# Last image of a hybrid convolution-attention block: six of its eight tiles go into the attention stage while the last two are still gathered

## What was changed

The last image's tiles are taken in two lots, `LATE`: tiles 0 to 5 and tiles 6 and 7. The first lot's `stage2_done` is signalled after the sums of tile 5, and projection, norm, parts and stacks of its 768 columns run around the attention of tile 6, on all three engines. Of a head's sixteen score steps nine need only the first lot (six of 128 queries by 512 keys, three of two query tiles by keys 512 to 767), seven need the second. The 36 early steps of the four heads are numbered 0 to 35, head by head; VectorE takes the maxima of steps 0 to 17 before the attention of tile 7, the others behind it, between the second lot's operations. The seven late steps of head 0 follow; those of heads 1 to 3 run inside the units of the head before, one for each of the first products (two at the first), and the row of maxima of the next head is made at the second product of a head's second unit and copied by ScalarE at the fifth, where it was made at the eighth and copied behind the unit. A tile's maxima are kept in three columns in place of two.

```diff
+LATE = ((0, T - 2), (T - 2, T))
+EARLY_STEPS, LATE_STEPS = T - 2 + (T - 2) // 2, 4 + (T - 2) // 2
 # ScalarE
+            def late_turn(p):
+                cols, n = late_columns(p)
+                act.wait_ge(s["o_transposed"], 3 + p + 1)
+                act.activation(tT[0:64, cols], turned_bank[p][0:64, 0:n], ACT.Copy).then_inc(s["oT_ready"], 1)
...
-                for t in (29, 30, 31):
-                    sampling(t)
+                sampling(29)
+                late_turn(0)
+                late_deviation(0)
+                late_parts(0)
+                sampling(30)
+                late_stacks(0)
+                sampling(31)
 
             def tail():
-                project(3)
-                stacks(3)
-                later_parts(3)
-                later_stacks(3)
+                late_turn(1)
+                late_deviation(1)
+                late_parts(1)
+                late_stacks(1)
+                keep_row(3, 0)
                 for u in range(UNITS):
-                    if u % 2 == 0:
-                        keep_row(3, u // 2)
-                    unit(3, u)
+                    unit(3, u, row=u // 2 + 1 if u % 2 and u < UNITS - 1 else None)
                 finish(3)
 # TensorE
-            SCORE_STEPS = [(0, 1), (2,), (3,), (4,), (5, 6), (7,), (8,), (9,), (10, 11), (12,), (13,), (14,), (15,)]
+            def late_score(n):
+                early = n < NH * EARLY_STEPS
+                h, i = divmod(n, EARLY_STEPS) if early else divmod(n - NH * EARLY_STEPS, LATE_STEPS)
...
+                if n >= 2:
+                    hold(pe, s["max_ready"], 3 * NH * 2 * T + n - 1, s["pe_mark"])
...
+                if early and i < last_tiles:
+                    products = [(i, 0, 512, 0)]
+                elif early:
+                    j = 2 * (i - last_tiles)
+                    products = [(j + k, 512, last_tiles * P, 256 * k) for k in range(2)]
+                elif i < 4:
+                    products = [(last_tiles + i // 2, 512 * (i % 2), 512 * (i % 2) + 512, 0)]
+                else:
+                    products = [(2 * (i - 4) + k, last_tiles * P, N, 256 * k) for k in range(2)]
...
+            def late_image():
+                A = NH * EARLY_STEPS
+                late_project(0)
+                keep_awake(3, 2)
+                late_output(0)
+                keep_awake(3, 8)
+                late_turn(0)
+                keep_awake(3, 3)
+                late_queries(0)
+                value_sums(30)
+                late_parts(0)
+                for h in range(NH):
+                    late_stack(0, h)
+                late_scores(0, 20)
+                late_project(1)
+                late_scores(20, 21)
+                late_output(1)
+                late_scores(21, 27)
+                late_turn(1)
+                late_scores(27, 29)
+                late_queries(1)
+                late_scores(29, 33)
+                late_parts(1)
+                late_stack(1, 0)
+                late_stack(1, 1)
+                late_scores(33, A + 3)
+                late_stack(1, 2)
+                late_scores(A + 3, A + 4)
+                late_stack(1, 3)
+                late_scores(A + 4, A + LATE_STEPS)
+                maxima_row(3, 0)
...
+            NEXT_SCORES = [(0, 1), (2,), (3,), (4,), (5,), (6,)] + [()] * 10
...
-                            for i in (SCORE_STEPS + [()] * 3)[hf * T + m]:
-                                scores(c, h + 1, i)
+                            for i in NEXT_SCORES[hf * T + m]:
+                                late_score(NH * EARLY_STEPS + (h + 1) * LATE_STEPS + i)
...
-                        if not apart and h < NH - 1 and (hf, m) == (1, T - 1):
+                        if not apart and h < NH - 1 and (hf, m) == (1, 1):
                             maxima_row(c, h + 1)
...
-            value_sums(30)
-            project(3)
-            stacks(3)
+            late_image()
 # VectorE
+            def late_maxima(first, end):
+                for n in range(first, end):
...
+                    dve.wait_ge(s["scores_ready"], 3 * NH * 2 * T + n + 1)
...
-                for t in (5, 6, 7):
-                    attend(3, t)
+                attend(3, 5)
+                finish_sum(3, 6)
                 dve.sem_inc(s["stage2_done"], 1)
+                late_mean(0)
+                late_variance(0)
+                late_scale(0)
+                attend(3, 6, summed=True)
+                late_parts(0, (0, 0))
+                for h in range(NH):
+                    late_keys(0, h)
+                late_maxima(0, 18)
+                attend(3, 7)
+                dve.sem_inc(s["stage2_done"], 1)
 
             def tail():
-                project(3)
-                stacks(3)
-                for h in range(NH):
-                    maxima(3, h)
+                A = NH * EARLY_STEPS
+                late_maxima(18, 21)
+                late_mean(1)
+                late_maxima(21, 23)
+                late_variance(1)
+                late_maxima(23, 25)
+                late_scale(1)
+                late_maxima(25, 30)
+                late_parts(1, (30, 31))
+                late_maxima(31, 33)
+                late_keys(1, 0)
+                late_keys(1, 1)
+                late_maxima(33, A + 4)
+                late_keys(1, 2)
+                late_keys(1, 3)
+                late_maxima(A + 4, A + LATE_STEPS)
+                late_row(0)
+                for h in range(1, NH):
+                    late_maxima(A + h * LATE_STEPS, A + (h + 1) * LATE_STEPS)
+                    late_row(h)
                 routed = route(3)
                 experts(3, *routed)
```

More of the change, by code:

```diff
@@ L227, in build @@
         kv_tokens = osum.rearrange("p (i c) -> p i c", i=T)
+        late_pmax = wide_nbr[:, 0:NH * T * 3].rearrange("p (h t k) -> p h t k", h=NH, t=T)
         wide_stage = stage.rearrange("p c n -> p (c n)")
@@ L261, in expert, with late_stack_bank, late_columns @@
             return expert_banks[t % len(expert_banks)]
+        turned_bank = [PA, PE]
+        late_q_bank, late_k_bank = [PA, PC[:, 0:512]], [PC, PC[:, 512:1024]]
+        def late_stack_bank(p, h, which):
+            if p == 0:
+                return (PA, PC)[which]
+            return ((PC[:, 0:512], PC[:, 512:1024]), (PD, PE))[h % 2][which]
+        def late_columns(p):
+            return slice(LATE[p][0] * P, LATE[p][1] * P), (LATE[p][1] - LATE[p][0]) * P
         names = """loaded loaded_c loaded_d zeroed steps0v steps0w xin_ready x_transposed stats_ready
@@ L548, in keep_row, with unit @@
                 act.activation(qs[KS:KS + 3, h * N:h * N + N], PA[KS:KS + 3, :], ACT.Copy).then_inc(s["row_kept"], 1)
-            def unit(c, u, t=None):
+            def unit(c, u, t=None, row=None):
                 for m in range(T):
@@ L553, in unit @@
                         sampling(t)
+                    if row is not None and m == 4:
+                        keep_row(c, row)
                     act.wait_ge(s["scoresT_ready"], c * (UNITS * T) + u * T + m + 1)
@@ L588, in heads, with late_deviation @@
                 finish(c)
+            def late_turn(p):
+                cols, n = late_columns(p)
+                act.wait_ge(s["o_transposed"], 3 + p + 1)
+                act.activation(tT[0:64, cols], turned_bank[p][0:64, 0:n], ACT.Copy).then_inc(s["oT_ready"], 1)
+            def late_deviation(p):
+                part = slice(*LATE[p])
+                act.wait_ge(s["sums1"], 3 * 2 + 2 * p + 1)
+                act.activation(sq[:, part], xc[:, part], ACT.Square).then_inc(s["sums1"], 1)
+                act.wait_ge(s["var1_ready"], 3 + p + 1)
+                act.activation(small[:, 96 + LATE[p][0]:96 + LATE[p][1]], small[:, 64 + LATE[p][0]:64 + LATE[p][1]],
+                               ACT.Sqrt).then_inc(s["std1_ready"], 1)
@@ new lines, in late_parts @@
+            def late_parts(p):
+                cols, n = late_columns(p)
+                act.wait_ge(s["tn_transposed"], 3 + p + 1)
+                act.activation(tT[0:64, cols], turned_bank[p][0:64, 0:n], ACT.Copy).then_inc(s["tT_ready"], 1)
+                act.wait_ge(s["q_done"], 3 + p + 1)
+                act.activation(qp[1][:, cols], late_q_bank[p][:, 0:n], ACT.Copy, scale=0.125)\
+                    .then_inc(s["parts1"], 1)
+                act.wait_ge(s["k_done"], 3 + p + 1)
+                act.activation(kp[1][:, cols], late_k_bank[p][:, 0:n], ACT.Copy).then_inc(s["parts1"], 1)
+                act.activation(qp[0][0:64, cols], late_q_bank[p][0:64, 0:n], ACT.Copy, scale=0.125)\
+                    .then_inc(s["parts1"], 1)
@@ new lines, in late_stacks @@
+            def late_stacks(p):
+                cols, n = late_columns(p)
+                act.wait_ge(s["parts2"], 3 * 4 + 4 * p + 1)
+                act.activation(qp[0][64:, cols], rq[64:, cols], ACT.Copy).then_inc(s["parts3"], 1)
+                act.activation(kp[0][0:64, cols], late_k_bank[p][0:64, 0:n], ACT.Copy).then_inc(s["parts1"], 1)
```

(171 more changed lines are left out.)

## What the kernel has to compute

```python
x = x + _L0_conv_ref(_gn(x), ...)            # deformable sampling, softmax over 9 taps, projection
t = _to_tokens(x)
t = t + _L1_attn_ref(_ln_t(t), ...)          # 1024 x 1024 scores for each of 4 heads
t = t + _L1_ffn_ref(_ln_t(t), ...)           # router, top 2 of 8 experts
x = _from_tokens(t, x)
```

## Baseline

| | before |
|---|---|
| time, median of 3 runs (range) | 1623.49 us (1621.16 to 1627.96) |
| profiled execution: time, span | 1622.58 us, 1620.8 us |
| busy: TensorE, VectorE, ScalarE, GpSimd | 68%, 54%, 28%, 64% |
| chain that ended last, by engine | GpSimd 47%, TensorE 19%, issue 18%, VectorE 12%, ScalarE 3%, DMA 2% |
| mean granted TensorE clock, share of full speed | 0.791 |
| last gather ends | about 1437 us |

### Its profile

How to read it: one execution, slowest core, us unless ns; L and a number is a source line. 1 busy time by engine, 2 the same in 40 slices (tenths; PEclk the granted TensorE clock), 3 DMA queues, 4 the chain that set the end, 5 groups by cost and what they waited for, 6 DMA issues and landing times.

```text
span 1620.8 us, 14795 instructions
## 1 busy us (share of the span) xinstructions
PE 1098.7 (68%) x5182; PEld 532.4 (33%) x5198; DVE 868.1 (54%) x1328; ACT 451.6 (28%) x719; POOL 1036.8 (64%) x1080
## 2 busy tenths in 40 slices
PE   3877977777639476666567767877567668307877
PEld 1535434443324342123333213433322214203213
DVE  5325567346553566553657653667565554635525
ACT  2323313223022033223033323221243221004551
POOL 7077777777777777777777777646777777730000
PEclk9977888977869767878577788788777778657797
DMA  4113222312222212211212121211211122200000
GB/s 143 64 49 117 56 59 56 118 53 59 62 53 85 88 50 56 56 55 53 60 54 54 56 56 53 57 41 48 59 52 53 55 54 56 60 28 1 0 1 7
DMA packets 69889, 90.63 MB, mean 56 GB/s; under 512 B 46400, under 2 KB 47424, under 8 KB 69568
## 3 DMA queue, kind: packets, MB, share of 16 engines
q0 software_dynamic: 33792, 69.27, 15.5%
q1 hardware_dynamic: 10880, 17.31, 3.1%
q10 hardware_dynamic: 25152, 3.15, 1.3%
HBM read 76.56 MB, written 13.11 MB: 55 GB/s over the span
## 4 chain that ended last, share of the span: by engine, by line
POOL 47%; PE 19%; issue 18%; DVE 12%; ACT 3%; DMA 2%; POOLq 0%; SPq 0%; ACTq 0%; DVEq 0%
POOL arena L359 47%; PE PB L950 2%; PE PA L830 2%; PE PB L844 1%; PE PC L991 1%; DVE arena L1251 1%; DVE arena L1254 1%; PE desk L711 1%; PE PA L929 1%; DVE arena L1272 1%; PE PD L818 1%; DVE arena L1394 1%; DVE arena L1215 1%; PE PE L818 1%; PE PA L744 1%
## 5 line engine op out<-in xcount | busy, mean ns | idle before, releaser
L359 POOL DMA_INDIRECT arena<-neighbourhoods,arena x1056 | 1006.9, 954 | 394.5 <-issue 366.7
L1333 DVE TENSOR_REDUCE pmax<-PA 128x1 f32<-128x512 f32 x256 | 166.6, 689 | 105.3 <-PE PA L929 105.2
L711 PE MATMUL desk<-arena,const 128*128 128x256 f32 x558 | 161.2, 421 | 84.1 <-DVE arena L1272 77.2
L991 PE MATMUL PC<-arena 99*128 99x512 bf16 x256 | 115.7, 502 | 105.6 <-ACT arena L555 86.7
L555 ACT ACTIVATE arena<-PC 128x512 f32<-128x512 f32 x256 | 142.6, 596 | 118.0 <-PE PC L991 117.0
L1251 DVE TENSOR_TENSOR arena<-arena,desk 128x2304 f32<-128x2304 f32 x32 | 81.7, 2554 | 137.1 <-DMA arena<-neighbourhoods,arena 135.4
L711 PEld LDWEIGHTS desk<-arena,const 128*128 128x128 f32 x558 | 117.2, 215 | 114.0 <-issue 95.0
L929 PE MATMUL PA<-arena 96*128 96x512 bf16 x256 | 100.9, 412 | 35.2 <-DVE pmax L1333 22.2
L1215 DVE TENSOR_TENSOR arena<-PA,arena 128x1024 f32<-128x1024 f32 x48 | 58.8, 1225 | 112.1 <-PE PC L830 102.2
L991 PEld LDWEIGHTS PC<-arena 99*128 99x128 bf16 x256 | 22.6, 101 | 235.3 <-issue 232.8
L950 PE MATMUL PB<-arena 128*32 128x512 f32 x512 | 90.7, 795 | 6.4 <-ACT ov L543 6.2
(11 more groups left out here) (245 smaller groups left out, 1547.8 us busy)
## 6 DMA issues: line engine op xcount, KB each, us to landing
arena<-neighbourhoods,arena POOLq DMA_INDIRECT x1056
neighbourhoods<-arena SPq DMA_DIRECT2D x8, 1280.0 KB
arena<-taps_in SPq DMA_DIRECT2D x1, 2768.0 KB, 11.8
whole_entries<-arena ACTq DMA_DIRECT2D x12, 128.0 KB, 2.5
arena<-whole_entries ACTq DMA_DIRECT2D x24, 64.0 KB, 2.5
const<-consts_in SPq DMA_DIRECT2D x1, 1084.0 KB, 9.4
y_out<-arena SPq DMA_DIRECT2D x4, 256.0 KB, 2.6
arena<-select_in SPq DMA_DIRECT2D x1, 768.0 KB, 13.2
```

What stands on the lines that cost most here:

```text
L359: pool.indirect_dma_start(out=nbr[:, h, j, :], out_offset=None, in_=tables[b], in_offset=bass.IndirectOffsetOnAxis(ap=slot[:, h, j:j + 1], ...
L711: last = pe.matmul(sdesk, cst("ident"), prod.rearrange("p (g j c) -> p g j c", g=G, j=K2)[:, :, k, :], start=(k == 0), stop=(k == K2 - 1))
L991: pe.matmul(t_bank[m % 2], ks[0:KS + 3, k:k + P], qs[0:KS + 3, q:q + 512], start=True, stop=True)\
L1333: V.tensor_reduce(pmax[:, i:i + 1], s_bank[i % 2], AX.X, ALU.max).then_inc(s["max_ready"], 1)
```

## On the chip

Change in run time: -1.0%.

| | before | after |
|---|---|---|
| time, median of 5 runs each (range) | 1624.9 us (1621.2 to 1628.0) | 1608.6 us (1601.9 to 1611.2) |
| ratio after / before, 95% interval | | 0.9896 (0.9868 to 0.9924) |
| profiled execution: time, span | 1622.58 us, 1620.8 us | 1601.91 us, 1600.1 us |

The kernel is faster by 1.0%, 16.3 us by the medians. The execution that was profiled is the fastest of the five, so its span differs by more, 20.7 us.

The account below looks back on a forecast made before the run. VectorE and the gathers were taken to alternate, with VectorE idling 21.7 us for tile 7's gather. First row 4 us earlier plus 7 us in the attention proper made 11 us off 1623.5: 1612.5 us, range 1604 to 1622.

Parts of the forecast that it names:

- the filled idle stretch: VectorE's 21.7 us idle for the gather of tile 7, which the change fills and more than fills.
- the first row: Copy of the last image's first row of maxima to come near 1496 us, 4 us earlier.
- the units: Attention proper: three heads with seven score steps each and the row sent mid-unit, 17.6 us each, gaining 7 us.
- Tile 7's delay: On VectorE, tile 7 starts near 1453 us, 13 to 14 us later than before, and ends near 1468.
- norm of six tiles: On VectorE after 1399.9 us, projection and norm of six tiles take 10 us.
- parts and stacks: On VectorE after 1399.9 us, behind tile 6's sums on TensorE at a low clock: 17 us.
- low clock: TensorE's clock at tile 6's sums, ahead of parts and stacks; taken as low within their 17 us.
- The second table load: Within tile 6's work after 1399.9 us, a second table load, included in its 12 to 13 us.
- the attention of tile 6: On VectorE after 1399.9 us, tile 6 takes 12 to 13 us with a second table load.
- the eighteen maxima: On VectorE ahead of tile 7: eighteen maxima at 0.65 to 0.8 us each, 13 us.
- From tile 7 to the first row: Behind tile 7: 25 maxima (17 us), the two tiles' own arithmetic and waits (about 8), the row (2 to 3).
- The other side: Stacks and scores 13 us later than estimated, all delaying tile 7: about 1626 us; chance of slower 0.08.

## Looking back

### Why the prediction was right, and where its sizes were off

The prediction said 11 us faster, 1612.5 us, with a range of 1604 to 1622. The measured median is 1608.6 us, 16.3 us below the kernel before, ratio 0.9896 (0.9868 to 0.9924). Direction and range were right, and so was the filled idle stretch. Both terms of its sum were too small, 4 us for the first row (8.6 measured) and 7 us for the units (12.3 measured), and the reason it gave for the second was incomplete. That the median still lies well inside the range is partly luck: in the profiled execution these terms make 20.9 us, which off the 1623.5 us it started from would be 1602.6, below the range. The timed medians, with up to 9 us of spread between runs of one kernel, gained 16.3.

**Main cause.** The gain comes from the early work on the first six tiles, above all the chain of projection, norm and stacks: it is done while tile 7 is gathered, on engines that stood idle (VectorE for 21.7 us, TensorE and ScalarE wholly from 1420 to 1440 us). With all score steps of heads 1 to 3 put back inside the units and the row of maxima back at its old place, so that of the change the early chain and head 0's nine early steps were left, the kernel took 1606.7 us (0.9871 of the kernel before), and its tail from tile 5's sums to the end was 202.0 us, against 200.7 with the whole change and 221.4 before. That is 19.4 of 20.7 us. The prediction had 7 of its 11 us come from the units, yet in this kernel they took 77.3 us, as long as before (77.0). No run takes head 0's nine steps apart from the chain; their maxima are 6.0 us of VectorE's time. Behind tile 7 the way to the first row's copy is 22.5 us in that kernel (1456.4 to 1478.9) where it was 46.1 before (1454.0 to 1500.1).

**The early score steps of the other heads gain nothing in all.** Against that kernel, doing nine steps of each of heads 1 to 3 ahead of the first row, with the row mid-unit, delays the first row by 11.8 us and shortens the units by 12.6. From 1436 to 1492 us VectorE is busy 48.2 of 55.7 us, so a maximum put there is paid, much as it is inside a unit.

**Tile 7's delay.** The prediction had tile 7 start 13 to 14 us later, near 1453, and end near 1468; it started 9.7 us later, at 1449.1, and ended at 1463.8. Mis-sized were the norm of six tiles (10 us said, 8.4 measured from 1399.8 to 1408.2) and parts and stacks (17 said, 14.2 measured from 1421.1 to 1435.3). The prediction took TensorE to be at a low clock there; the granted clock was 0.50, the 1.2 GHz level, only up to about 1425 us and 0.99 from then to 1437. The second table load was there, and the attention of tile 6 took 13.0 us as said. As the prediction had it, the eighteen maxima stood ahead of tile 7 (12.5 us, 13 said), but that delay cost nothing: with them taken behind tile 7, the row came 4.4 us later in the tail and not earlier, because VectorE then idled 4.75 us for the gather and had the same work after it (one trace each; by time the two kernels are equal, 0.9895 and 0.9896).

**From tile 7 to the first row.** 28 us were said (25 maxima, the second lot's own work, the row), 27.8 measured (1463.8 to 1491.6). With the earlier start the first row came 8.6 us sooner instead of 4.

**The units.** 7 us were said, for three heads at 17.6 us and a last one at 17.2: 70.0 us from the first row's copy to the last products. It was 64.7, so 12.3 us were gained. The prediction counted mainly score steps; it did not price the handover between heads, where TensorE waits for the next head's row, and it left the last head as it was. In the changed kernel with the row put back at the unit's end the stretch is 75.4 us, only 1.6 below before, and in the kernel before with the row mid-unit and all sixteen steps in the first unit it is 78.8. The last head shows what a handover costs without any score step: its first unit took 10.2 us with the row behind the unit before, and 6.9 with the row mid-unit. Of the 3.3 us, 1.7 are the wait itself and 1.5 the clock (rounded). With the clock at 1.00 behind the wait instead of 0.72 the unit took 8.6 us, in one kernel with five products whose result nobody reads put into the wait and in one without them. Part of this moves and is not saved: with the row mid-unit the unit before took 7.75 us (1533.96 to 1541.71) where with the row at its end it took 6.9. So the early steps do have a use inside the units: they make the room in which the row can be made early. That use is paid for ahead of the first row.

**The other side.** The strongest way to a slower kernel, early work 13 us later than estimated and all of it in front of tile 7, did not happen: the maxima began at 1435.9, about 3.5 us ahead of the 1439.4 that the prediction's own terms add up to.

What stays open is the spread of up to 9 us between runs of one kernel. Seven traces, one of each kernel, reach tile 5's sums between 1398.5 and 1407.9 us though the work up to there is the same in all these kernels; no run shows why, and differences of 2 or 3 us between these kernels, such as the whole change against the early chain with head 0's nine steps, are below it.

### What to carry to other kernels

Where the last piece of a pipelined input is awaited, let the whole chain of dependent small steps (projection, norm, stacking) run on the part that is there; here the serial chain gained from that, while bulk work on the engine that was full afterwards only changed its place. Price the handover between two stages of an inner loop on its own: look for a unit that has the handover but none of the work you mean to move. A short wait on TensorE can cost about as much again in granted clock as in waiting (1.5 beside 1.7 us at the last head here), but need not: read the clock behind each wait.

### What the runs showed that was not expected

- The granted clock can fall behind a short wait of TensorE for a row, and does not always. With the row put back at the unit's end it was 1.00 ahead of the second and third wait (2.44 and 2.28 us) and 0.63 and 0.72 over the 6 us that begin with them. With the score steps of heads 1 to 3 back in the units as well it fell behind the second wait and stayed at 1.00 behind the third, though TensorE had been busy much alike ahead of both, 7.1 of the 8 us from 1510 and 7.0 of the 8 us from 1532. What decides is not shown.
- With five products put into each wait, they start 0.215 us apart at the last one ((1.24 - 0.38) / 4, the last product taking 0.38), and the granted clock there was 1.00. The Trainium skill, "TensorE: Matmul & The Clock Gate", section "Wait — 56ns, not 53.3ns?", gives about 215.7 ns from start to start for 512 columns at the high clock; the trace agrees.
- In the kernel with the row at the unit's end, these five products at each handover went with 4.8 us less from the first row to the last products and left the time where it was (0.9936 against 0.9929); in the one trace of each the clock was lower in the 15 us behind (0.77 against 0.89).
- The exponential of tile 6 had to load its table again. ScalarE's timeline after:

```profile
1414.71 0.79 ACT L628 ACTIVATE arena<-PA 64x768 bf16<-64x768 f32 x1
1415.52 1.28 ACT L503 ACT_TABLE_LOAD   x1
1416.81 0.23 ACT L503 ACTIVATE arena<-arena 128x36 f32<-128x36 f32 x1
```

VectorE waited 2.18 us for that exponential instead of 0.30, part of it for the copies ahead of the load. The Trainium skill, "ScalarE: Activation LUTs", section "What ACT_TABLE_LOAD costs", states 1283 ns for the load, which the trace shows, and about 1380 ns of draining besides; here the load begins 0.02 us after the copy and the exponential right behind the load, so the measured 1.28 us decide.
